# Gated cross-attention with a mixture of experts on eight cores: reordered rows, heads, value blocks, front and end, and all keys from one fp32 matmul

## The chip, the cores and the metric

One Trainium2 chip, all 8 of its cores. Each core computes 4 of the 32 batches by itself; nothing is exchanged. The time is device microseconds (us) of the slowest core.

## The reference

`x` is [32, 56, 128], the context [32, 1500, 96]. There are 16 heads of 8, and 8 experts with 512 hidden units of which each token uses 2.

```python
x = x + tanh(g_xattn[0]) * cross_attention(layernorm(x), ctx_768, ctx_768)  # 56 queries, 1500 keys per batch
x = x + tanh(g_ffn[0]) * moe(layernorm(x))
# cross_attention: softmax((q Wq + bq)(ctx Wk + bk)^T / sqrt(8)) (ctx Wv + bv), per head, then Wo, bo
# moe: softmax gates, the top 2 of 8 kept and normalised; gelu(x W1 + b1) W2 + b2 per expert, summed by gate
```

## The kernel before

The program is written out by hand in five instruction streams (TensorE, VectorE, ScalarE, GpSimd, SyncE), which meet only at semaphores. Each engine takes its own stream in order. A core goes through its 4 batches (b = 0 to 3) one behind the other.

Keys. `key_job(b, g)` projects 500 keys (g = 0 to 2) of the context, which lies transposed in `ctxT[b % 2]` with a row of ones for the bias. For batches 0 and 1 that is one fp32 matmul (L1010, two records in the trace). For batches 2 and 3 it is three matmuls in the reduced type float32r: ScalarE rounds the context to `ctx_h` (`round_ctx`, at CTX_STEPS), GpSimd subtracts to get `ctx_l` (`ctx_low`), and `wk_h x ctx_h + wk_l x ctx_h + wk_h x ctx_l` are summed in PSUM (L1016, L1017, L1019). ScalarE copies the result out to `key_full`, GpSimd splits it into `key_h` and `key_l`, and SyncE's DMAs lay `key_h`, `key_l` and `key_h` again one below the other into `keys`, for each group of four heads.

Maxima. The softmax needs each query's maximum before it starts. `max_job(b, i)` is one float32r matmul 128 x 500 on TensorE (L1037, into one of three banks of `prep_ps`) and one `reduce_max` on VectorE (L755). A batch has 21: i = 0 to 11 for the first half of the heads, i = 12 to 20 for the second. Behind the last of each half VectorE (`spread_maxima`) makes `neg_max` and its diagonal `max_diag` (512 or 384 wide), and TensorE transposes it with a matmul against ones, `row_job(b, n)` (L1046, bank `misc_ps`). ScalarE (L640; VectorE in batch 0, L778) copies that row into `q_quad`, as a further row of the contraction, so that the score matmuls subtract the maximum themselves.

Values. `value_job(b, g)` is four fp32 matmuls (L1056, 8 records), read by ScalarE.

Scores. The stream has 96 units `u`, 24 steps for each batch. A unit is a pair of score matmuls (L1092, 97 x 224) into one of three banks of `scores_ps`, and one exponential on ScalarE (L704) into one of SLOTS x 2 places of `prob`. After every GROUP-th unit (6) `value_unit` weighs the values of the last GROUP units in a block (L1105, 8 records a unit, 48 a group), and adds into `pv_ps`.

Order around the change. Between the units TensorE does the jobs of a table, `steps[b, step]`, and the other engines take their part of the same table in the same order. It is made from constants: MAX_STEPS[b] has the steps at which the next maximum is computed (for the next batch), ROW_LAG how many steps behind the last maximum of a half its row comes, KEY_STEPS and VALUE_STEPS where keys and values of later batches are projected; ACC_STEP, HEADS_STEP, PROJECT_STEP and TOKENS_STEP take the attention of the first two batches (tile 0 of tokens) through normalisation, Wo, the residual and the second layernorm during batch 2; logits, gates and the first seven hidden blocks follow in batch 3. FRONT is the list of jobs ahead of the first unit. When a row is due it is put ahead of the other jobs of its step:

```python
                    if i in (FIRST_MAXES - 1, NM - 1):
                        late = STEPS * b + step + ROW_LAG
                        steps[late // STEPS, late % STEPS].insert(0, ("row", nb, int(i == NM - 1)))
```

Most jobs of the stream (keys, values, rows, acc, heads, project, tokens, logits, gates, biases) go through one bank, `misc_ps`. Each waits until the job ahead of it in that bank has been read (`claim`, with `bank_wait` from `read_of`): a row waits for `k_full_ready` if a key stands ahead of it, a key behind a row waits for `rows_placed`.

The end. Behind the last unit come the last value group, the last hidden block of tile 0, and tile 1's heads, Wo (project), residual, tokens and logits, with expert products of tile 0 (`second`, L1191, one 0.87 us block for each expert) between them; then hidden and second blocks of tile 1, to the store of the output.

Of the kernel before, what the change touches and what calls it, by code (L numbers as in the profile page):

```python
# [48 lines left out]
def gated_xattn_moe(nc, x, ctxT_in, key_in, query_in, later_in, W1, W2, out):  # L49
# [47 lines left out]
    SPREAD = (5, 6, 7, 8, 10, 11, 12, 13, 15, 16, 17, 18, 19, 21, 22, 23)
    MAX_STEPS = {0: (0, 1, 2, 3, 4, 5, 6, 7, 8, 10, 11, 12, 13, 15, 16, 17, 18, 19, 21, 22, 23),
                 1: (0, 1, 2, 3, 4) + SPREAD, 2: (0, 1, 2, 3, 4) + SPREAD, 3: (0, 1, 2, 3, 4, 5, 6)}
    ROW_LAG = 2  # L100
# [6 lines left out]
    CTX_STEPS = (6, 9, 12)  # L107
# [4 lines left out]
    with ExitStack() as stack:  # L112
# [360 lines left out]
        def _(pool):  # L473
# [143 lines left out]
        def _(act):  # L617
# [80 lines left out]
            for u, (b, t, n) in enumerate(units):  # L698
# [7 lines left out]
                if b + 2 < B and step in CTX_STEPS:  # L706
                    round_ctx(b + 2, CTX_STEPS.index(step))
# [33 lines left out]
        def _(dve):  # L741
# [579 lines left out]
```

## Time and profile before

| what | value |
|---|---|
| median of 3 runs | 142.79 us (142.77 to 144.78) |
| the profiled execution | 142.4 us |
| its span, slowest core (core 6) | 140.2 us |
| spans of the 8 cores | 139.3 to 140.2 us |
| granted clock of TensorE, every core | 1.000 |

The span goes from the first to the last instruction of a core; the execution's own time has 2.2 us more around it. A row of a timeline gives start, length, engine, line and operation, what is written and read, and in square brackets how long the engine was idle ahead of it and what released it. Successive matmuls overlap: how long one occupies TensorE is read from the difference of two starts, not from its length.

### The profile page before, as it was taken

To read this page: it belongs to the slowest core of one execution; us is meant where nothing else is said; L and a number is where in the kernel's file an instruction comes from. 1 tells how busy PE (TensorE), PEld (TensorE's weight loads), DVE (VectorE), ACT (ScalarE), POOL (GpSimd) and SP (SyncE) were. 2 spreads that over 40 slices of the span, in tenths; PEclk is the share of its full clock that TensorE was granted. 3 is DMA by queue.
4 is the path that set the end of the run, shared out by engine and by line. 5 is a ranking of instruction groups with operands and counts; after the bars stand their busy time and mean duration, and the time that the engine had idled before them with its cause. 6 is when DMAs were issued, how large, how long until landed. Compare 5 with 4: busy or idle time off the path is not lost.

```text
span 140.1 us, 3737 instructions; the slowest of 8 cores (139.3 to 140.2 us)
## 1 busy us (share of the span) xinstructions
PE 127.2 (91%) x1478; PEld 107.7 (77%) x1478; DVE 90.5 (65%) x197; ACT 82.9 (59%) x172; POOL 56.2 (40%) x74
## 2 busy tenths in 40 slices
PE   6889987989998999997987979897999979999993
PEld 3237846978877987886875868786998969999992
DVE  5626998859866767357797647778843454577442
ACT  3176453859867779777764646875646792336400
POOL 5239979877948824963950200004000002400000
PEclk9999999999999999999999999999999999999999
DMA  4883579999950799300499989990000000000000
GB/s 104 173 248 93 130 133 247 231 230 231 218 150 7 163 194 226 80 5 0 84 204 226 203 213 304 299 319 22 0 5 0 5 0 0 5 2 16 0 0 16
DMA packets 5343, 16.75 MB, mean 120 GB/s; under 512 B 1231, under 2 KB 2476, under 8 KB 5326
## 3 DMA queue, kind: packets, MB, share of 16 engines
q1 hardware_dynamic: 5038, 16.25, 48.6%
q10 hardware_dynamic: 288, 0.27, 0.7%
q8 instruction: 11, 0.18, 0.6%
q14 instruction: 6, 0.05, 0.1%
HBM read 7.15 MB, written 0.11 MB: 52 GB/s over the span
## 4 chain that ended last, share of the span: by engine, by line
PE 72%; DVE 16%; issue 3%; DMA 3%; ACT 3%; SPq 1%; ACTq 0%
PE pv_ps L1105 14%; PE prep_ps L1037 12%; PE scores_ps L1092 11%; PE prep_ps L1191 10%; DVE part_max L755 9%; PE misc_ps L1056 5%; PE prep_ps L1175 5%; PE scores_ps L1175 5%; DMA ctx_gelu<-ctxT_dram 3%; DVE max_diag L768 3%; PE misc_ps L1046 2%; PE scores_ps L1010 1%; PE pv_ps L1010 1%; ACT key_full L632 1%; DVE neg_max L763 1%
## 5 line engine op out<-in xcount | busy, mean ns | idle before, releaser
L755 DVE TENSOR_REDUCE part_max<-prep_ps 128x1 f32<-128x500 f32 x84 | 52.7, 673 | 20.5 <-PE prep_ps L1037 20.1
L704 ACT ACTIVATE prob_all<-scores_ps 125x448 f32<-125x448 f32 x96 | 47.0, 547 | 17.6 <-PE scores_ps L1092 17.3
L1092 PE MATMUL scores_ps<-q_quad,keys 97*125 97x224 f32 x192 | 37.0, 281 | 0.5 <-DVE q_quad L778 0.5
L1092 PEld LDWEIGHTS scores_ps<-q_quad,keys 97*125 97x125 f32 x192 | 32.4, 188 | 4.4 <-issue 1.1
L1037 PE MATMUL prep_ps<-key_h,q_h 128*128 128x500 f32 x84 | 35.0, 428 | 0.4 <-DVE q_h L921 0.4
L1105 PE MATMUL pv_ps<-prob_all,val_gelu 125*17 125x112 f32 x768 | 21.5, 260 | 0.0
L1037 PEld LDWEIGHTS prep_ps<-key_h,q_h 128*128 128x128 f32 x84 | 15.7, 190 | 4.5 <-issue 2.9
L1105 PEld LDWEIGHTS pv_ps<-prob_all,val_gelu 125*17 125x17 f32 x768 | 17.5, 97 | 1.8
L540 POOL TENSOR_TENSOR key_l<-key_full,key_h 128x500 fp32r<-128x500 f32 x12 | 15.0, 1254 | 3.1 <-ACT key_full L632 2.4
L528 POOL TENSOR_TENSOR key_h<-key_full,zero 128x500 fp32r<-128x500 f32 x9 | 9.7, 1074 | 5.9 <-ACT key_full L632 5.9
L477 POOL TENSOR_TENSOR var_eps<-mean_var,ln_eps_c 112x1 f32<-112x1 f32 (+1 forms) x3 | 0.6, 193 | 27.8 <-DVE mean_var L745 27.8
L513 POOL TENSOR_TENSOR lexp<-euler,logit 112x8 f32<-112x8 f32 x2 | 3.3, 1652 | 20.8 <-DVE logit L841 20.8
L550 POOL TENSOR_TENSOR ctx_l<-ctx_gelu,ctx_h 97x500 fp32r<-97x500 f32 x6 | 7.6, 1259 | 7.4 <-ACT ctx_h L649 7.4
L1056 PE MATMUL misc_ps<-query_w,ctx_gelu 97*125 97x128 f32 x72 | 9.6, 275 | 0.9 <-DVE x2T L825 0.8
L1056 PEld LDWEIGHTS misc_ps<-query_w,ctx_gelu 97*125 97x125 f32 x72 | 8.9, 187 | 1.6 <-DVE x2T L825 1.0
L891 DVE SCALAR_TENSOR_TENSOR x_out<-prep_ps,gates_all,x_out 112x128 f32<-112x128 f32 x16 | 5.6, 348 | 5.7 <-PE prep_ps L1191 5.6
L654 ACT ACTIVATE val_gelu<-misc_ps 125x512 f32<-125x512 f32 x9 | 5.4, 599 | 5.6 <-PE misc_ps L1056 5.6
L1175 PE MATMUL prep_ps<-x2T,w 128*128 128x112 f32 x64 | 8.6, 277 | 0.0
L899 DVE TENSOR_TENSOR ctx_gelu<-prep_ps,later 128x448 f32<-128x448 f32 x8 | 5.0, 625 | 5.4 <-PE prep_ps L1175 5.3
L503 POOL TENSOR_TENSOR q_quad<-q_mix,query_w 96x224 fp32r<-96x224 f32 x16 | 8.5, 555 | 0.0
L1175 PEld LDWEIGHTS prep_ps<-x2T,w 128*128 128x128 f32 x64 | 7.8, 191 | 0.3 <-issue 0.2
L1191 PE MATMUL prep_ps<-w,ctx_gelu 128*112 128x128 f32 x64 | 8.0, 274 | 0.0
(121 smaller groups left out, 163.1 us busy)
## 6 DMA issues: line engine op xcount, KB each, us to landing
keys<-key_h SPq DMA_DIRECT2D x28, 187.5 KB, 4.5
w<-W_dram SPq DMA_DIRECT2D x8, 512.0 KB, 10.3
keys<-key_l SPq DMA_DIRECT2D x14, 187.5 KB, 4.3
ctx_gelu<-ctxT_dram SPq DMA_DIRECT2D x3, 562.5 KB, 6.3
ctx_gelu<-ctxT_dram SPq DMA_DIRECT2D x3, 187.5 KB, 4.4
keys<-key_h SPq DMA_DIRECT2D x4, 125.0 KB, 2.3
keys<-key_h SPq DMA_DIRECT2D x4, 62.5 KB, 2.0
keys<-key_l SPq DMA_DIRECT2D x2, 125.0 KB, 2.4
```

Source lines behind the costliest of these rows:

```text
L503: last = nc.gpsimd.tensor_tensor(out=q_quad[b % 2][0:3 * QR, g].rearrange("p (h q) -> p h q", q=NQ), in0=q_mix[:, g:g + 1, tokens].to_broa ...
L528: nc.gpsimd.tensor_tensor(out=key_h[b % 2][:, GT * g:GT * g + GT].rearrange("c t p -> c (t p)"), in0=key_full[:, i % NG], in1=zero[:].to_b ...
L540: nc.gpsimd.tensor_tensor(out=key_l[b % 2][:, tiles].rearrange("c t p -> c (t p)"), in0=key_full[:, i % NG], in1=key_h[b % 2][:, tiles].re ...
L550: nc.gpsimd.tensor_tensor(out=ctx_l[:, i % 2], in0=ctxT[b % 2][:, GT * g:GT * g + GT].rearrange("c t p -> c (t p)"), in1=ctx_h[:, i % 2].b ...
L704: nc.scalar.activation(prob_of(u), scores_ps[0:KP, u % BANKS, 0:HALF], ACT.Exp, scale=SCALE).then_inc(exp_done, 1)
L755: nc.vector.reduce_max(part_max[:, m, g:g + 1], max_bank(b, i)[:, 0:CK], AX_X).then_inc(max_reduced, 1)
L1037: mm(max_bank(b, i)[:, 0:CK], q_h[b % 2][:].rearrange("p h q -> p (h q)")[:, m * P:(m + 1) * P], key_h[b % 2][:, GT * g:GT * g + GT], star ...
L1056: last = mm(bank[0:KP, t * D:(t + 1) * D], ctxT[b % 2][:, GT * g + t], wv_rows, start=True, stop=True)
L1092: last = mm(scores_ps[0:KP, u % BANKS, (g % 2) * QN:(g % 2 + 1) * QN], keys[0:KS, b % 2, g, t], q_quad[b % 2][0:KS, g], start=True, stop=True)
L1105: last = mm(pv_ps[VW * j:VW * j + VC, r * PQ:(r + 1) * PQ], val[b % 2][:, t, J * r + j, :], prob_of(u)[:, j * PQ:(j + 1) * PQ], start=(t = ...
L1175: last = mm(bank[:, sl * TP:(sl + 1) * TP], w1[:, e, sl * P:(sl + 1) * P], x2T[:, t * TP:(t + 1) * TP], start=True, stop=True)
L1191: last = mm(second_bank(k), gelu[t][:, e, sl * TP:(sl + 1) * TP], w2[:, e, sl * D:(sl + 1) * D], start=(sl == 0), stop=(sl == SL - 1))
```

## The change

- GROUP goes from 6 to 8 units and SLOTS from 7 to 6.
- Keys of batches 2 and 3 are projected by the same fp32 matmul as those of 0 and 1. `round_ctx`, `ctx_low`, the split weights, their tiles and semaphores go.
- FRONT: the key (1, 1) goes ahead of the maximum (0, 10), the value block (1, 0) ahead of the first row, and the value block (1, 1) is added behind it; both have banks of their own.
- MAX_STEPS: in batches 0 to 2 two maxima stand at step 12 and two at step 17, none at step 18, and in batches 1 and 2 none at step 5. ROW_LAG goes from 2 to 3.
- HEADS, PROJECT and TOKENS go from steps 5, 7, 13 to 6, 10, 16.
- The end: two expert blocks ahead of tile 1's heads, six ahead of its first hidden block.

```diff
-    SLOTS = 7
+    SLOTS = 6
-    GROUP = 6
+    GROUP = 8
...
-             ("max", 0, 7), ("max", 0, 8), ("key", 1, 0), ("max", 0, 9), ("max", 0, 10), ("key", 1, 1),
-             ("max", 0, 11), ("key", 1, 2), ("max", 0, 12), ("max", 0, 13), ("row", 0, 0), ("value", 1, 0),
-             ("max", 0, 14)]
+             ("max", 0, 7), ("max", 0, 8), ("key", 1, 0), ("max", 0, 9), ("key", 1, 1), ("max", 0, 10),
+             ("max", 0, 11), ("key", 1, 2), ("max", 0, 12), ("max", 0, 13), ("value", 1, 0), ("row", 0, 0),
+             ("value", 1, 1), ("max", 0, 14)]
...
+    NEXT = (6, 7, 8, 10, 11, 12, 12, 13, 15, 16, 17, 17)
+    MAX_STEPS = {0: (0, 1, 2, 3, 4, 5) + NEXT + (19, 21, 22, 23), 1: (0, 1, 2, 3, 4) + NEXT + (19, 21, 22, 23),
+                 2: (0, 1, 2, 3, 4) + NEXT + (19, 21, 22, 23), 3: (0, 1, 2, 3, 4, 5, 6)}
+    ROW_LAG = 3
     KEY_STEPS = (9, 14, 20)
-    VALUE_STEPS = {0: (None, 2, 6), 1: (2, 5, 11), 2: (9, 14, 20)}
-    ACC_STEP, HEADS_STEP, PROJECT_STEP, TOKENS_STEP = 3, 5, 7, 13
+    VALUE_STEPS = {0: (None, None, 5), 1: (2, 5, 11), 2: (9, 14, 20)}
+    ACC_STEP, HEADS_STEP, PROJECT_STEP, TOKENS_STEP = 3, 6, 10, 16
-    CTX_STEPS = (6, 9, 12)
...
-                if b < 2:
-                    mm(bank[:, 0:CK], wk_rows, ctxT[b % 2][:, GT * g:GT * g + GT], start=True, stop=True
-                       ).then_inc(k_projected, 1)
-                else:
-                    i = NG * (b - 2) + g
-                    pe.wait_ge(wk_l_ready, 1)
-                    pe.wait_ge(ctx_h_ready, i + 1)
-                    mm(bank[:, 0:CK], wk_h[:], ctx_h[:, i % 2], start=True, stop=False)
-                    mm(bank[:, 0:CK], wk_l[:], ctx_h[:, i % 2], start=False, stop=False)
-                    pe.wait_ge(ctx_l_ready, i + 1)
-                    mm(bank[:, 0:CK], wk_h[:], ctx_l[:, i % 2], start=False, stop=True).then_inc(k_projected, 1)
+                elif g == 0:
+                    pe.wait_ge(ctx_loaded[b % 2], 16 * ((b + 1) // 2))
+                mm(bank[:, 0:CK], wk_rows, ctxT[b % 2][:, GT * g:GT * g + GT], start=True, stop=True
+                   ).then_inc(k_projected, 1)
...
             transpose_acc(1)
+            second(0)
+            second(1)
             transpose_heads(1)
-            second(0)
+            second(2)
             project(1)
-            second(1)
-            second(2)
             second(3)
+            second(4)
             transpose_tokens(1)
-            second(4)
+            second(5)
             make_logits(1)
             for e in range(NE):
                 hidden(1, e)
-                if e + 5 < NE:
-                    second(e + 5)
+                if e + 6 < NE:
+                    second(e + 6)
```

VectorE's order at the end follows: `add_expert` 0 and 1 stand around `copy_headsT`, the others one place later each.

TensorE before, batch 0 from the value group at step 18 to the row (1, 0) at step 21. L1092 are scores, L1105 the value group, L1037 maxima, L1016 to L1019 the split key, L1046 the row:

```order
L1105 MATMUL pv_ps<-prob_all,val_gelu 17x112 x24
L1037 MATMUL prep_ps<-key_h,q_h 128x500
L1092 MATMUL scores_ps<-q_quad,keys 125x224 x2
L1037 MATMUL prep_ps<-key_h,q_h 128x500
L1092 MATMUL scores_ps<-q_quad,keys 125x224 x2
L1016 MATMUL misc_ps<-ctx_h,wk_h 128x500
L1017 MATMUL misc_ps<-ctx_h,wk_l 128x500
L1019 MATMUL misc_ps<-ctx_l,wk_h 128x500
L1092 MATMUL scores_ps<-q_quad,keys 125x224 x2
L1046 MATMUL misc_ps<-max_diag,ones_r 128x512
```

The same engine in the changed kernel, from the value group at step 16 to the unit behind the key at step 20. L1046 are now scores, L1059 the value group, L991 maxima, L1000 the row, L972 the key:

```order
L1059 MATMUL pv_ps<-prob_all,val_gelu 17x112 x32
L991 MATMUL prep_ps<-key_h,q_h 128x500
L1046 MATMUL scores_ps<-q_quad,keys 125x224 x2
L991 MATMUL prep_ps<-key_h,q_h 128x500 x2
L1046 MATMUL scores_ps<-q_quad,keys 125x224 x4
L991 MATMUL prep_ps<-key_h,q_h 128x500
L1046 MATMUL scores_ps<-q_quad,keys 125x224 x2
L1000 MATMUL misc_ps<-max_diag,ones_r 128x512
L972 MATMUL misc_ps<-ctx_gelu,key_w 128x500
L1046 MATMUL scores_ps<-q_quad,keys 125x224 x2
```

Between the group and the row there were two maxima, three scores and a key; now there are four maxima (the fourth belongs to the next half) and four scores, and the key stands directly behind the row, in the same bank.

TensorE before, batch 2 from the unit ahead of the last maximum of the batch's stream to the project job (L1124 heads, L1130 project):

```order
L1092 MATMUL scores_ps<-q_quad,keys 125x224 x2
L1037 MATMUL prep_ps<-key_h,q_h 128x500
L1124 MATMUL misc_ps<-key_w,heads 128x112
L1092 MATMUL scores_ps<-q_quad,keys 125x224 x2
L1105 MATMUL pv_ps<-prob_all,val_gelu 17x112 x24
L1037 MATMUL prep_ps<-key_h,q_h 128x500
L1092 MATMUL scores_ps<-q_quad,keys 125x224 x2
L1046 MATMUL misc_ps<-max_diag,ones_r 128x384
L1037 MATMUL prep_ps<-key_h,q_h 128x500
L1130 MATMUL misc_ps<-later,headsT 112x128
```

The changed kernel at the same place (L1078 heads, L1000 the row (2, 1)):

```order
L991 MATMUL prep_ps<-key_h,q_h 128x500
L1046 MATMUL scores_ps<-q_quad,keys 125x224 x4
L991 MATMUL prep_ps<-key_h,q_h 128x500
L1078 MATMUL misc_ps<-key_w,heads 128x112
L1046 MATMUL scores_ps<-q_quad,keys 125x224 x2
L1000 MATMUL misc_ps<-max_diag,ones_r 128x384
L991 MATMUL prep_ps<-key_h,q_h 128x500
L1046 MATMUL scores_ps<-q_quad,keys 125x224 x2
L1059 MATMUL pv_ps<-prob_all,val_gelu 17x112 x32
```

The value group stood between heads and the row; now it stands behind the row, and project has moved three steps on.

VectorE in the changed kernel there (L715 a maximum, L756 and L764 the normalisation, L773 the copy that frees the bank behind heads):

```order
L756 RECIPROCAL den_inv<-misc_ps 112x16
L764 TENSOR_TENSOR heads<-misc_ps,den_inv 112x8x8 x2
L715 TENSOR_REDUCE part_max<-prep_ps 128x1
L723 TENSOR_REDUCE neg_max<-part_max 128x3
L728 TENSOR_TENSOR max_diag<-neg_max,key_w 128x384
L715 TENSOR_REDUCE part_max<-prep_ps 128x1
L773 COPY headsT<-misc_ps 128x112
```

Before, two maxima stood between the normalisation and `neg_max`, and the copy of `headsT` followed `max_diag` directly; now one of the two stands ahead of the normalisation, and the copy has a further maximum ahead of it.

## Rows read from the trace of the kernel before

**Rows 1.** The page, TensorE's part of the engine table.
```profile
PE 127.4 (91%) x1478; PEld 108.2 (77%) x1478; DVE 90.4 (65%) x197; ACT 82.7 (59%) x172; POOL 56.2 (40%) x74
```

**Rows 2.** Timeline of TensorE, batch 0, steps 18 to 21: start, length (us).
```profile
38.21 0.40 PE L1092 MATMUL scores_ps<-q_quad,keys 97*125 97x224 f32 x2
38.54 1.34 PE L1105 MATMUL pv_ps<-prob_all,val_gelu 125*17 125x112 f32 x48
39.82 0.49 PE L1037 MATMUL prep_ps<-key_h,q_h 128*128 128x500 f32 x1
40.15 0.38 PE L1092 MATMUL scores_ps<-q_quad,keys 97*125 97x224 f32 x2
40.36 0.40 PE L1037 MATMUL prep_ps<-key_h,q_h 128*128 128x500 f32 x1
40.60 0.38 PE L1092 MATMUL scores_ps<-q_quad,keys 97*125 97x224 f32 x2
40.82 0.39 PE L1016 MATMUL misc_ps<-ctx_h,wk_h 97*128 97x500 f32 x1
...
41.49 0.37 PE L1092 MATMUL scores_ps<-q_quad,keys 97*125 97x224 f32 x2
42.68 0.47 PE L1046 MATMUL misc_ps<-max_diag,ones_r 128*128 128x512 f32 x1 [0.81 <-DVE max_diag L768]
42.99 0.39 PE L1037 MATMUL prep_ps<-key_h,q_h 128*128 128x500 f32 x1
```

**Rows 3.** Waits: engine, line, waited for; us in total, times, longest.
```profile
PE misc_ps L1046 <- DVE max_diag L768: 3.0, 4, 0.8
...
PEld misc_ps L1046 <- ACT val_gelu L654: 1.4, 2, 0.8
...
PE misc_ps L1124 <- DVE heads L804: 1.3, 2, 0.8
...
PE misc_ps L1130 <- ACT q_quad L640: 0.8, 1, 0.8
PE misc_ps L1056 <- DVE x2T L825: 0.8, 1, 0.8
```

**Rows 4.** Chain that ended last, in the front: one fp32 key job.
```profile
18.17 0.84 PE scores_ps L1010 x2
```

**Rows 5.** Timeline of TensorE, batch 1, steps 11 and 12.
```profile
54.90 0.39 PE L1037 MATMUL prep_ps<-key_h,q_h 128*128 128x500 f32 x1
55.44 1.14 PE L1056 MATMUL misc_ps<-query_w,ctx_gelu 97*125 97x128 f32 x8
56.33 0.35 PE L1092 MATMUL scores_ps<-q_quad,keys 97*125 97x224 f32 x1
```

**Rows 6.** Timeline of VectorE behind the value group of rows 2.
```profile
40.35 1.26 DVE L755 TENSOR_REDUCE part_max<-prep_ps 128x1 f32<-128x500 f32 x2 [0.99 <-PE prep_ps L1037]
...
41.84 0.69 DVE L768 TENSOR_TENSOR max_diag<-neg_max,key_w 128x512 fp32r<-128x512 f32 x1
43.41 1.85 DVE L755 TENSOR_REDUCE part_max<-prep_ps 128x1 f32<-128x500 f32 x3 [0.88 <-PE prep_ps L1037]
```

**Rows 7.** Timeline of ScalarE at the same place.
```profile
43.19 0.58 ACT L640 ACTIVATE q_quad<-misc_ps 1x512 fp32r<-1x512 f32 x1 [0.47 <-PE misc_ps L1046]
```

**Rows 8.** Timeline of VectorE, batch 2, steps 0 to 6.
```profile
69.04 2.43 DVE L755 TENSOR_REDUCE part_max<-prep_ps 128x1 f32<-128x500 f32 x4 [0.96 <-PE prep_ps L1037]
...
71.67 0.35 DVE L804 TENSOR_TENSOR heads<-misc_ps,den_inv 112x64 f32<-112x64 f32 x2
71.94 1.25 DVE L755 TENSOR_REDUCE part_max<-prep_ps 128x1 f32<-128x500 f32 x2
...
73.90 0.26 DVE L813 COPY headsT<-misc_ps 128x112 f32<-128x112 f32 x1
```

**Rows 9.** Timeline of TensorE at the end: project and tokens of tile 1.
```profile
116.04 0.38 PE L1130 MATMUL misc_ps<-later,headsT 128*112 128x128 f32 x2
...
118.88 0.26 PE L1136 MATMUL misc_ps<-key_w,xn 112*128 112x112 f32 x1
```

More of the change, by code:

```diff
@@ L88, in gated_xattn_moe @@
              ("max", 0, 3), ("max", 0, 4), ("value", 0, 1), ("max", 0, 5), ("max", 0, 6), ("value", 0, 2),
-             ("max", 0, 7), ("max", 0, 8), ("key", 1, 0), ("max", 0, 9), ("max", 0, 10), ("key", 1, 1),
-             ("max", 0, 11), ("key", 1, 2), ("max", 0, 12), ("max", 0, 13), ("row", 0, 0), ("value", 1, 0),
-             ("max", 0, 14)]
+             ("max", 0, 7), ("max", 0, 8), ("key", 1, 0), ("max", 0, 9), ("key", 1, 1), ("max", 0, 10),
+             ("max", 0, 11), ("key", 1, 2), ("max", 0, 12), ("max", 0, 13), ("value", 1, 0), ("row", 0, 0),
+             ("value", 1, 1), ("max", 0, 14)]
     FRONT_BANKS = {("key", 0, 0): "pv", ("key", 0, 1): "second", ("key", 0, 2): "third", ("value", 0, 0): "misc",
                    ("value", 0, 1): "pv", ("value", 0, 2): "third", ("key", 1, 0): "first",
-                   ("key", 1, 1): "second", ("key", 1, 2): "pv", ("value", 1, 0): "pv", ("row", 0, 0): "misc"}
+                   ("key", 1, 1): "second", ("key", 1, 2): "pv", ("value", 1, 0): "first", ("value", 1, 1): "pv", ("row", 0, 0): "misc"}
     FRONT_MAXES = 15
[L97 to L100, printed above, removed]
+    NEXT = (6, 7, 8, 10, 11, 12, 12, 13, 15, 16, 17, 17)
+    MAX_STEPS = {0: (0, 1, 2, 3, 4, 5) + NEXT + (19, 21, 22, 23), 1: (0, 1, 2, 3, 4) + NEXT + (19, 21, 22, 23),
+                 2: (0, 1, 2, 3, 4) + NEXT + (19, 21, 22, 23), 3: (0, 1, 2, 3, 4, 5, 6)}
+    ROW_LAG = 3
     KEY_STEPS = (9, 14, 20)
-    VALUE_STEPS = {0: (None, 2, 6), 1: (2, 5, 11), 2: (9, 14, 20)}
-    ACC_STEP, HEADS_STEP, PROJECT_STEP, TOKENS_STEP = 3, 5, 7, 13
+    VALUE_STEPS = {0: (None, None, 5), 1: (2, 5, 11), 2: (9, 14, 20)}
+    ACC_STEP, HEADS_STEP, PROJECT_STEP, TOKENS_STEP = 3, 6, 10, 16
     LOGITS_STEP, GATES_STEP, BIAS_STEP = 3, 18, 20
@@ L705, in _ @@
                                      ).then_inc(exp_done, 1)
-                if b + 2 < B and step in CTX_STEPS:
-                    round_ctx(b + 2, CTX_STEPS.index(step))
                 for job in jobs_after(u):
@@ L965, in _ @@
             normalise(1)
+            add_expert(0)
             copy_headsT(1)
+            add_expert(1)
             residual(1)
-            add_expert(0)
+            add_expert(2)
             norm_apply(1, 1, xn2, x1[:, 1])
-            add_expert(1)
+            add_expert(3)
             copy_tokens(1)
-            add_expert(2)
+            add_expert(4)
             for i in range(3):
                 gate(1, i)
-            add_expert(3)
-            add_expert(4)
+            add_expert(5)
             for e in range(NE):
-                if e + 5 < NE:
-                    add_expert(e + 5)
+                if e + 6 < NE:
+                    add_expert(e + 6)
                 if e % 2:
@@ L1262, in _ @@
                 hidden(1, e)
-                if e + 5 < NE:
-                    second(e + 5)
+                if e + 6 < NE:
+                    second(e + 6)
                 if e == NE - 2:
```

34 lines of the change are left out of this document (removed).

## The prediction

> **What bounds the kernel now.** I read the page's engine table first: TensorE is busy for 127.4 of 140.2 us [rows 1]. A share says nothing of where the other time lies, so next comes TensorE's timeline between two value groups [rows 2], as differences between starts, since ends are pipelined. A score unit (2 matmuls, L1092) takes 0.22 us of the queue, a maximum (L1037) 0.23 to 0.24, a group of 48 records at L1105 1.28. Everything is back to back until 41.49; then the row transposition (L1046) comes 1.19 us after a score unit that needs 0.22. So the queue is dense, and what can be won is its work and about ten holes. The view of waits names them [rows 3]: TensorE waits for VectorE's `max_diag` 3.0 us over four rows, for `heads` 1.3, for ScalarE's copy of a row 0.8, for `x2T` 0.8. By starts each hole is some 0.15 larger (the one in [rows 2] is 0.97, its idle 0.81), because the matmuls ahead are still draining. TensorE works strictly in order, so I follow its queue and price each edit by what TensorE does and what it then waits for. The clock is not a term: it is granted in full.
>
> **Work on TensorE.**
> Value groups: 48 records last 1.34, one 0.26 (ending [rows 2]), so they start every (1.34 - 0.26)/47 = 0.023 us. 48 need 1.10, but the group takes 1.28, the score ahead of it 0.33 where 0.22 is usual, the maximum behind it 0.33 where 0.24 is: 0.38 us of overhead a group. With groups of 8 there are 12 for 16: -4 x 0.38 = **-1.5**.
> Keys of batches 2 and 3: the three rounded matmuls take 0.67 (40.82 to 41.49 in [rows 2]), others up to 0.02 more; take 0.69. The fp32 matmul that takes their place exists already, for batches 0 and 1, at 0.84 [rows 4]. 6 x 0.15 = **+0.9**. The Trainium skill (FP8 and Floating Point Precision, section TensorE Precision Notes) says that true fp32 goes through the array in four passes. Three reduced passes against four would make it 0.92, or +1.4 for the six, 0.5 more than the row; the row has this very shape, so it stands.
> The block ("value", 1, 1) goes into the front, beside the wait for the first row. One block takes 0.89 (55.44 to 56.33 [rows 5]): **-0.9**.
> What leaves ScalarE and GpSimd (6 roundings, 6 subtractions, the split weights) is hidden in the main, since TensorE doesn't wait there; only in batch 1 do roundings crowd out the copy that the value block needs: 54.90 to 55.44 is 0.30 over a maximum's 0.24 [rows 5], with smaller ones around it. Between -0.3 and -1.0; I take **-0.6**.
> Front: the maximum (0, 10) now stands behind an fp32 key (0.84), directly ahead of (0, 11), so VectorE reduces the two in a row. The first row, and all behind it, comes 0 to 0.6 later; I take **+0.4**.
>
> **Rows, first half: three places (step 20 of batches 0, 1, 2).** Before [rows 2, 6]: from the first maximum after the group (39.82) VectorE starts its reduction 0.53 later, ends the second at 41.61 and the diagonal at 42.53, and the row starts at 42.68, 0.15 behind it: 2.86. Now three maxima lie between group and row, (9), (10), (11). Three in a row last 1.85, not 1.26 [rows 6]: the row can't start before 2.86 + 0.59 = 3.45. TensorE has until it 0.33 + 3 maxima x 0.24 + 4 scores x 0.22 = 1.93. It waits 1.52, not 0.97: three times +0.55. So the third step of lag doesn't pay: the key that used to fill 0.67 ahead of the row has gone behind it, and the work of two more steps is less than one reduction more.
> And a second wait opens. The key (in batch 2 the value block) now follows the row directly, on the same bank `misc`, and must wait for ScalarE to have read the row: the copy starts at 43.19, 0.51 after the row, lasts 0.58 [rows 7], and 0.15 to release makes 1.24; the row itself takes 0.31 (42.68 to 42.99). Hole: 0.93, three times. Nothing hides it: behind the key stand the score units, and ScalarE and VectorE run dry. In batch 2 the copy of `x2T` now goes ahead of the two last reductions, +0.2. Together 1.65 + 2.8 + 0.2 = **+4.6**. From both sides: 0 if both waits were hidden, +5.5 if ScalarE's copy stands behind a late exponential each time.
>
> **Rows, second half, and the output's first steps.** Batch 0: the row (0, 1) waited for ScalarE's copy of the value block just ahead (half of the 1.4 in [rows 3]): -0.7, gone behind the group of 8. But the key at the next step waits for VectorE's copy of the row: +0.4. **-0.3**.
> Batch 1: the row (1, 1) comes without a group ahead of it: **+0.2**.
> Batch 2: before, holes at heads and at project, 0.5 and 0.81 idle, 1.6 by starts [rows 3]. Now `heads` is ready as before, 3.66 after the first of the four maxima (69.04 - 0.53; normalised at 72.02, + 0.15) [rows 8], and TensorE is there at 3.2 (0.33, 5 maxima, 6 scores and four transposes of about 0.35): 0.45. Behind it comes the row (2, 1), with no group between, and it needs the bank that `headsT` is copied from. VectorE still has a reduction (ends at 4.1), the two steps of the diagonal (0.8), another reduction (0.6) and the copy (0.26) to do: released at 5.9, TensorE there at 4.0: 1.9. Then project waits 0.4 for the copy of a value block. 2.75 for 1.6: **+1.1**.
> The value block that waited for `x2T` [rows 3] no longer does, since tokens goes behind a group: **-1.0**.
> Batch 3: the row (3, 1) gets 5 maxima ahead and no group between. The row is ready at 2.86 + 3 x 0.59, less 0.15 for the narrower diagonal, 4.5; TensorE is there at 3.05 (0.33, 4 maxima, 7 scores, the logits' 0.2): 1.4 for 1.0: **+0.4**.
> Doubled maxima (steps 12 and 17): three banks let TensorE run ahead of VectorE, which reduces one in 0.59 where a step costs TensorE 0.45; then it waits. At step 12 of batch 0 `bo_gated` is in its queue too, in batch 2 the residual: **+0.7** (0 to 1.2).
>
> **End.** Before, one hole of 1.0 at heads (0.8 idle, the longer of the two in [rows 3]). Two experts now fill it. But from project (116.04) to tokens (118.88) [rows 9] 2.7 us pass on VectorE and GpSimd, and three experts just covered them; two cover 1.97, so 0.75 of it comes back. Later six hidden blocks follow each other without an expert between, and GELU on ScalarE may cost 0.3. Net **0**, -0.4 to +0.4.
>
> **Sum**: -1.5 + 0.9 - 0.9 - 0.6 + 0.4 + 4.6 - 0.3 + 0.2 + 1.1 - 1.0 + 0.4 + 0.7 + 0 = **+4.0**. The profiled execution took 142.4 (span 140.2), so 146.4; the median of the runs, 142.79, is 0.4 above it: **146.8 us**, +2.8%. A measurement of this kernel tells about 2% from no change.
>
> **Rivals.**
> A. Only the longer wait is real, the read-back is not: ScalarE's copy runs earlier than I think. For it: ScalarE is idle there. Against: 0.51 from row to copy is latency, with ScalarE idle too [rows 7]. 4.0 - 2.8: 144.0 us.
> B. Other side: the lag of three steps works. If VectorE has the diagonal done when TensorE arrives, at the three places and in batch 2, the +4.6 and +1.1 become 0 and the shorter queue decides: 4.0 - 5.7 = -1.7, 141.1 us. It decides once the waits there grow by less than 1.7 in all. Against it: VectorE starts idle behind the group, 0.53 late, and 3 x 0.59 + 0.92 don't fit into 1.93.
> C. Larger groups starve the others: 1.7 us without a new maximum or score, 11 times, each giving back 0.2 as a late exponential or reduction. For it: VectorE waits 0.9 to 1.0 behind a group already [rows 6, 8]. Against: that hasn't held TensorE up. 149.0 us.
> D. Fp32 keys cost 0.92: 147.3 us. The Trainium skill's rule above would say so; the row of 0.84 speaks against it.
>
> **How the numbers follow.** Mine 0.71, A 0.11, B 0.05, C 0.09, D 0.04. The uncertain terms (waits, front, doubled maxima, end) add to about 1.3 either way: 145.5 to 148.1 for mine. Towards A and C the range goes to **144.2 to 148.6**; B is left out. Slower by over 2% means above 145.65: mine for the greater part (0.60), C and D: 0.73. Within 2%: the rest of mine, A, most of B: 0.23. Faster by over 2%: 0.04.
>
> **What would show it.** In the changed trace: groups of 64 records, 1.65 to 1.7 between starts; key L972 on `misc` at 0.84; the three 512-wide rows with a wait of about 1.4 for `max_diag`, the key or value block behind each with 0.8 for `q_quad`; the row (2, 1) waiting for `headsT`, not the diagonal; no hole at (0, 1) or `x2T`; the end as long as before. Rows that start less than 3 us after the first maximum behind their group, or keys that follow them without a hole, would make the forecast wrong.

## The result, and the profile after

| | forecast | measured |
|---|---|---|
| median | 146.8 us (144.2 to 148.6) | 156.86 us (4 runs, 155.63 to 158.06) |
| ratio to before (142.78) | 1.028 | 1.0874 [1.0713, 1.1035] |
| profiled execution, and span of its slowest core | 146.4, 144.2 | 155.63, 153.8 |

Slower, as forecast, but by three times as much; the time lies outside the range. Ratios are taken from the fast executions of each kernel alone (here 155.63 and 155.94, mean 155.8), without those that took over 1.5% more than the fastest or in which a whole die was slower than the other.

The first view to read is that of the cores; its columns are in its first line.

```profile
core: us from the first to the last instruction, mean granted TensorE clock
core 0: 147.3 us, clock 0.977
...
core 4: 149.4 us, clock 0.965
core 5: 153.8 us, clock 0.933
```

Before, all cores lay within 0.9 us at a clock of 1.000. Now they spread over 6.5 us, and the longer ones have, in the main, the lower clock. As an estimate, which takes TensorE to be what everything waits for, the lower level took (1 - 0.977) x 147.3 = 3.4 us of core 0 and (1 - 0.933) x 153.8 = 10.3 us of core 5. Without them 143.9 and 143.5 remain, 0.3 to 0.7 below the forecast span. So the forecast's sum is close to this kernel at full clock, and what it lacks is the clock. Where it falls is in the page, in 40 slices, in tenths of full speed (before, only nines):

```profile
PEclk9999999999978999985796999879699999999999
```

TensorE's timeline on core 5 at the place that answers to [rows 2]:

```profile
36.23 1.73 PE L1059 MATMUL pv_ps<-prob_all,val_gelu 125*17 125x112 f32 x64
37.89 0.50 PE L991 MATMUL prep_ps<-key_h,q_h 128*128 128x500 f32 x1
...
39.60 0.38 PE L1046 MATMUL scores_ps<-q_quad,keys 97*125 97x224 f32 x2
41.35 0.47 PE L1000 MATMUL misc_ps<-max_diag,ones_r 128*128 128x512 f32 x1 [1.37 <-DVE max_diag L728]
42.49 1.10 PE L972 MATMUL misc_ps<-ctx_gelu,key_w 97*128 97x500 f32 x2 [0.67 <-ACT q_quad L611]
...
44.19 0.65 PE L991 MATMUL prep_ps<-key_h,q_h 128*128 128x500 f32 x1
44.64 0.60 PE L1046 MATMUL scores_ps<-q_quad,keys 97*125 97x224 f32 x2
...
46.01 2.37 PE L1059 MATMUL pv_ps<-prob_all,val_gelu 125*17 125x112 f32 x64
48.31 0.50 PE L991 MATMUL prep_ps<-key_h,q_h 128*128 128x500 f32 x1
```

The group of 64 takes 1.66 by starts, the row comes 1.75 behind a score unit that needs 0.22 (hole 1.53), the key 1.14 behind a row that needs 0.31 (hole 0.83). Then, with nothing to wait for, a maximum takes 44.64 - 44.19 = 0.45 where it took 0.24, and the next group 2.30 for 1.66. The same stretches as windows: us, then the busy time of PE, PEld, DVE, ACT and POOL, the granted clock, the DMA share and GB/s.

```profile
36.00:40.00 4.00, 3.98 (x79) 3.30 (x77) 2.25 (x4) 2.34 (x6) 2.27 (x2) 1.00 0.97 231
40.00:44.00 4.00, 1.98 (x8) 1.19 (x8) 1.72 (x4) 1.70 (x4) 0.00 (x0) 1.00 0.10 29
44.00:47.40 3.40, 3.40 (x41) 2.94 (x43) 2.04 (x3) 2.18 (x5) 3.02 (x3) 0.50 0.02 5
47.40:60.00 12.60, 12.57 (x170) 10.92 (x163) 7.49 (x13) 8.62 (x18) 5.06 (x8) 1.00 0.86 185
64.00:67.90 3.90, 2.06 (x13) 1.46 (x11) 3.30 (x6) 2.37 (x5) 0.34 (x1) 1.00 0.00 0
67.90:74.60 6.70, 6.47 (x49) 4.89 (x53) 2.04 (x3) 2.83 (x6) 3.66 (x4) 0.50 0.07 15
...
81.50:84.90 3.40, 3.40 (x60) 2.90 (x62) 0.68 (x1) 1.02 (x2) 0.00 (x0) 0.50 1.00 206
```

The reader is to see the pattern: a piece in which TensorE is busy for only half (1.98 of 4.00, 2.06 of 3.90), with the holes in it, then a piece at 0.50, the lower level of 1.2 GHz, in which it is busy nearly throughout. (In the second pattern the clock falls at 67.9, just before the second hole ends at 68.13.) The penalty therefore falls on the work behind the hole and not on the hole, and no row of waits lists it. Core 5 has five such pieces, 20 us in all; core 0 has two, core 1 three. The first begins on every core between 42.2 and 44.9 us, behind the first pair of holes.

Not every pair does this. Of the three pairs the first and the third (behind the rows at 41.35 and 97.08 on core 5) brought the clock down on all eight cores, the second (66.99) on cores 2, 3, 5 and 6 only. Core 0 has its second pair at 66.58 and 67.73, inside a stretch at full clock:

```profile
42.20:45.60 3.40, 3.40 (x10) 2.23 (x10) 0.68 (x1) 1.42 (x3) 0.96 (x1) 0.50 0.00 0
...
60.00:93.00 33.00, 26.70 (x374) 21.58 (x372) 21.47 (x43) 19.24 (x40) 9.87 (x13) 1.00 0.60 151
```

The other pieces stand behind the row (2, 1), on cores 2, 3, 5 and 6, and about the row (3, 1), on all but core 0.

TensorE's share of busy time (90%, before 91% [rows 1]) hides the lower clock, since slow matmuls count as busy: 138.2 us for 1472 records against 127.4 for 1478. How many pieces a core gets also differs between executions of this one program: the slowest core has 0.933 where the program took 155.63 and 155.94 us, and 0.923 or 0.924 where it took 157.61 to 158.06.

The waits answer to [rows 3]:

```profile
PE misc_ps L1000 <- DVE max_diag L728: 4.2, 3, 1.4
...
PE misc_ps L1000 <- DVE headsT L773: 1.5, 1, 1.5
```

Three rows that wait 1.4 each for the diagonal, for four with 0.6 to 0.8 before, and a new wait for `headsT`; ahead of the jobs behind the rows the timelines have [0.67 <-ACT q_quad], three times.

### The profile page after: what moved, and what is told of

Its sections match the earlier page's. It is cut to its first block, busy times and chain, and to the rows that moved or that the text cites. A ratio compares the mean times of both kernels' runs of the same rounds, so it can differ in the third digit from the quotient of the medians.

```text
span 153.7 us, 3701 instructions; the slowest of 8 cores (147.3 to 153.8 us)
## 1 busy us (share of the span) xinstructions
PE 138.0 (90%) x1472; PEld 114.8 (75%) x1472; DVE 89.4 (58%) x197; ACT 80.9 (53%) x166; POOL 48.3 (31%) x66
## 4 chain that ended last, share of the span: by engine, by line
PE 75%; DVE 15%; DMA 3%; ACT 2%; issue 2%; SPq 1%; POOL 0%
PE pv_ps L1059 15%; PE prep_ps L991 12%; PE scores_ps L1046 11%; DVE part_max L715 8%; PE prep_ps L1145 8%; PE prep_ps L1129 5%; PE misc_ps L1010 5%; PE scores_ps L1129 5%; PE misc_ps L972 4%; DMA ctx_gelu<-ctxT_dram 3%; PE misc_ps L1000 2%; DVE max_diag L728 2%; PE scores_ps L972 2%; ACT q_quad L611 1%; PE pv_ps L1010 1%
## 5 line engine op out<-in xcount | busy, mean ns | idle before, releaser
L715 DVE TENSOR_REDUCE part_max<-prep_ps 128x1 f32<-128x500 f32 x84 | 53.4, 673 | 33.7 <-PE prep_ps L991 33.1
L1046 PE MATMUL scores_ps<-q_quad,keys 97*125 97x224 f32 x192 | 41.5, 311 | 0.5 <-ACT val_gelu L616 0.5
L1046 PEld LDWEIGHTS scores_ps<-q_quad,keys 97*125 97x125 f32 x192 | 35.6, 205 | 7.5 <-issue 3.7
L991 PE MATMUL prep_ps<-key_h,q_h 128*128 128x500 f32 x84 | 36.2, 454 | 0.6 <-DVE q_h L881 0.4
L1059 PE MATMUL pv_ps<-prob_all,val_gelu 125*17 125x112 f32 x768 | 23.5, 280 | 0.0
L1059 PEld LDWEIGHTS pv_ps<-prob_all,val_gelu 125*17 125x17 f32 x768 | 20.0, 106 | 2.1 <-ACT prob_all L666 0.4
L991 PEld LDWEIGHTS prep_ps<-key_h,q_h 128*128 128x128 f32 x84 | 16.4, 203 | 4.5 <-issue 2.2
L1000 PE MATMUL misc_ps<-max_diag,ones_r 128*128 128x512 f32 (+1 forms) x8 | 3.8, 479 | 6.9 <-DVE max_diag L728 4.2
L1129 PE MATMUL prep_ps<-x2T,w 128*128 128x112 f32 x64 | 9.4, 295 | 0.0
L1129 PEld LDWEIGHTS prep_ps<-x2T,w 128*128 128x128 f32 x64 | 8.7, 208 | 0.3 <-issue 0.2
L972 PE MATMUL misc_ps<-ctx_gelu,key_w 97*128 97x500 f32 x12 | 7.3, 691 | 1.6 <-ACT q_quad L611 1.4
L1129 PE MATMUL scores_ps<-x2T,w 128*128 128x112 f32 x64 | 7.9, 277 | 0.0
```

What stands on the lines that cost most here:

```text
L715: nc.vector.reduce_max(part_max[:, m, g:g + 1], max_bank(b, i)[:, 0:CK], AX_X).then_inc(max_reduced, 1)
L972: mm(bank[:, 0:CK], wk_rows, ctxT[b % 2][:, GT * g:GT * g + GT], start=True, stop=True).then_inc(k_projected, 1)
L991: mm(max_bank(b, i)[:, 0:CK], q_h[b % 2][:].rearrange("p h q -> p (h q)")[:, m * P:(m + 1) * P], key_h[b % 2][:, GT * g:GT * g + GT], star ...
L1046: last = mm(scores_ps[0:KP, u % BANKS, (g % 2) * QN:(g % 2 + 1) * QN], keys[0:KS, b % 2, g, t], q_quad[b % 2][0:KS, g], start=True, stop=True)
L1059: last = mm(pv_ps[VW * j:VW * j + VC, r * PQ:(r + 1) * PQ], val[b % 2][:, t, J * r + j, :], prob_of(u)[:, j * PQ:(j + 1) * PQ], start=(t = ...
L1129: last = mm(bank[:, sl * TP:(sl + 1) * TP], w1[:, e, sl * P:(sl + 1) * P], x2T[:, t * TP:(t + 1) * TP], start=True, stop=True)
```

## The experiments

**e1_fill.** Theory 1 says that the clock falls because of TensorE's holes. If so, the lower stretches must go when the holes are filled, although every wait stays. The filling is matmuls on constants, written into a score bank that the next score unit overwrites; nothing of the computation is left out.

```diff
+            def keep_busy(u, count):
+                pe.wait_ge(exp_done, u + 1 - BANKS + 1)
+                for i in range(count):
+                    mm(scores_ps[:, (u + 1) % BANKS, 0:TOK], ones_r[:], q_round[:], start=True, stop=True)
...
+                    if job[0] == "row":
+                        keep_busy(u, {(1, 0): 13, (2, 0): 13, (3, 0): 13, (2, 1): 14, (3, 1): 10}.get(job[1:], 0))
+                    if job in (("key", 2, 2), ("key", 3, 2), ("value", 3, 2)):
+                        keep_busy(u, 6)
+                    if job == ("heads",):
+                        keep_busy(u, 3)
                     do(job)
```

> The changed kernel with matmuls on constants (ones against the rounded queries, 128x224, results thrown away) put into TensorE's queue where it waits: 13 ahead of each 512-wide row of batches 1 to 3, 6 between that row and the key or value block behind it, 3 ahead of heads, 14 ahead of row (2,1), 10 ahead of row (3,1). Order and waits stay. Theory 1 (the holes have the length that was forecast, and the rest of the loss is the lower granted clock that follows idle stretches): the granted clock is 1.0 or nearly so on all cores, all spans lie near 144, the time at 146 to 147 us. Theory 2 (fp32 keys or groups of 8 lower the clock, idle stretches have nothing to do with it): clock 0.92 to 0.98 as in the changed kernel, 155 to 158 us.

Measured: 146.83 us (146.72 to 146.99), ratio 1.0254 [1.02, 1.0308], spans 144.2 to 145.1, all eight clocks 1.000, and no lower than 0.999 in the other three executions. TensorE's timeline, core 1:

```profile
38.19 0.49 PE L991 MATMUL prep_ps<-key_h,q_h 128*128 128x500 f32 x1
...
40.21 1.71 PE L998 MATMUL scores_ps<-q_round,ones_r 128*128 128x224 f32 x13
41.76 0.40 PE L1006 MATMUL misc_ps<-max_diag,ones_r 128*128 128x512 f32 x1
42.00 0.82 PE L998 MATMUL scores_ps<-q_round,ones_r 128*128 128x224 f32 x6
42.83 1.10 PE L972 MATMUL misc_ps<-ctx_gelu,key_w 97*128 97x500 f32 x2
...
43.98 0.40 PE L991 MATMUL prep_ps<-key_h,q_h 128*128 128x500 f32 x1
44.22 0.38 PE L1052 MATMUL scores_ps<-q_quad,keys 97*125 97x224 f32 x2
44.44 0.40 PE L991 MATMUL prep_ps<-key_h,q_h 128*128 128x500 f32 x1
```

The row still starts 3.57 us behind the first maximum (3.46 in the changed kernel), the key 1.07 behind the row. Nothing useful happens earlier, TensorE even does more, and the kernel is 9.0 us faster than the changed one's 155.8 (10.0 by the medians): behind the key a maximum takes 0.24 again. This shows the cause, and gives the changed kernel's time at full clock: within 0.1 us of the forecast.

**e2_key_first.** Which of the reorderings makes the holes? Here the row of step 20 goes behind the key (in batch 2 the value block), as in the kernel before; everything else stays as changed.

```diff
-                        steps[late // STEPS, late % STEPS].insert(0, ("row", nb, int(i == NM - 1)))
+                        rows_due.append((late, ("row", nb, int(i == NM - 1))))
...
+        for late, job in rows_due:
+            steps[late // STEPS, late % STEPS].insert(len(steps[late // STEPS, late % STEPS]) if late % STEPS == 20 else 0, job)
```

> The changed kernel with the row of step 20 put behind the key or value block of that step instead of ahead of it (three places). Theory 1: the wait for the read-back (0.84 each) goes and the wait for the diagonal falls from 1.53 to about 0.7, so 5.0 us less at full clock; the clock stays at 1.0 at these three places, and can still fall at rows (2,1) and (3,1). Spans of cores at full clock near 139, the slowest core 139 to 143, the time 141 to 145 us. Theory 2: the clock is as low as in the changed kernel (0.93 on the slowest core) and the time is 150 us or more.

Measured: 145.20 us (144.85 to 145.33), ratio 1.0136 [1.0081, 1.019]; spans 140.3 to 143.5, clocks 0.976 to 1.000. Moving one job by one place, three times, gives back 10.6 us of the 155.8 (11.7 by the medians). At the three places TensorE now waits once, 0.85 by starts on core 1 (idle 0.68 in the row), for ScalarE's copy of the key or value block ahead of it, and no core's clock falls there. The waits' own length is some 4 us of it: core 5, at full clock throughout, took 140.3, where all cores of e1 took 144.2 or more. What is left of the lower clock, one or two pieces on seven of the eight cores, begins at 72.9 to 74.8 us, behind heads and the row (2, 1), and at 97.0 to 98.7, about the row (3, 1) and its hole. The longest span is 0.5 above what was expected, the time 0.2. Core 7, by windows:

```profile
36.00:50.00 14.00, 13.32 (x192) 11.13 (x191) 9.51 (x18) 9.76 (x21) 8.44 (x10) 1.00 0.68 152
72.00:80.00 8.00, 6.46 (x85) 5.19 (x85) 3.19 (x7) 2.71 (x6) 0.00 (x0) 0.79 0.92 207
96.00:103.00 7.00, 5.90 (x83) 5.07 (x82) 4.24 (x15) 2.92 (x7) 1.65 (x1) 0.76 0.01 2
```

**e6_before_key_behind_row.** The other way round: the kernel before, with its rounded keys and groups of 6, gets only the pair of holes.

```diff
-    KEY_STEPS = (9, 14, 20)
-    VALUE_STEPS = {0: (None, 2, 6), 1: (2, 5, 11), 2: (9, 14, 20)}
+    KEY_STEPS = (9, 14, 21)
+    VALUE_STEPS = {0: (None, 2, 6), 1: (2, 5, 11), 2: (9, 14, 21)}
...
+        for b in range(3):
+            row, top, block = steps[b, 21]
+            steps[b, 21] = [row, block, top]
```

> The kernel before (groups of 6, split keys, two steps of lag) with the key or value block of step 20 put directly behind the row of step 21, three places. So it gets the changed kernel's pair of holes without its fp32 keys or groups of 8. Theory 1: holes of about 1.65 and 0.85 instead of 0.97; +1.5 each, 4.5 us at full clock (span 144.7), and the granted clock falls behind these places, so 148 to 154 us. Theory 2 (the pair of holes isn't enough): clock 1.0 on all cores, 147.3 us.

Measured: 152.82 us (152.69 to 153.87), ratio 1.0675 [1.0608, 1.0743]; spans 146.3 to 150.6, clocks 0.954 to 0.988. TensorE's timeline, core 1:

```profile
42.31 0.47 PE L1049 MATMUL misc_ps<-max_diag,ones_r 128*128 128x512 f32 x1 [1.49 <-DVE max_diag L771]
43.45 0.79 PE L1019 MATMUL misc_ps<-ctx_h,wk_h 97*128 97x500 f32 x1 [0.67 <-ACT q_quad L643]
```

The window with the second hole and what comes behind it, on the same core:

```profile
42.50:46.00 3.50, 2.83 (x8) 2.21 (x8) 0.48 (x1) 1.25 (x3) 0.23 (x1) 0.56 0.03 7
```

The pair alone costs 9 to 10 us, of which its own length explains three times (1.49 + 0.67) less what stood at those places before, about 4. Neither fp32 keys nor groups of 8 are needed. Here too not every pair brings the clock down: the first does on five cores (1, 2, 3, 4 and 7), the second and the third on four each.

**e3_before_fp32_keys.** A rival for the clock: fp32 matmuls themselves. The kernel before, with the fp32 key for batches 2 and 3, the roundings and `wk_h`, `wk_l` gone.

```diff
-                    mm(bank[:, 0:CK], wk_h[:], ctx_h[:, i % 2], start=True, stop=False)
-                    mm(bank[:, 0:CK], wk_l[:], ctx_h[:, i % 2], start=False, stop=False)
-                    pe.wait_ge(ctx_l_ready, i + 1)
-                    mm(bank[:, 0:CK], wk_h[:], ctx_l[:, i % 2], start=False, stop=True).then_inc(k_projected, 1)
...
+                mm(bank[:, 0:CK], wk_rows, ctxT[b % 2][:, GT * g:GT * g + GT], start=True, stop=True
+                   ).then_inc(k_projected, 1)
...
```

> The kernel before with the keys of batches 2 and 3 from one fp32 matmul and the splitting taken out, nothing else. Forecast terms: +0.9 for the matmuls, -0.3 to -1.0 for ScalarE's relief, so 142.5 to 143.4 us at clock 1.0. Theory 2 (fp32 keys lower the clock): clock under 1.0 on several cores and 145 us or more.

Measured: 143.66 us (142.72 to 143.87, 10 runs), ratio 1.0018 [0.9976, 1.0061], clocks 0.999 and 1.000 in the profiled execution. In six of the others one or two cores show 0.988, as in the kernel before. The median is 0.3 above the range that was expected, but the kernel before took 143.19 beside it. The rival is out, and the term (+0.9 - 0.6) lies inside the interval.

**e4_before_group8.** The kernel before with larger groups alone.

```diff
-    SLOTS = 7
+    SLOTS = 6
...
-    GROUP = 6
+    GROUP = 8
```

> The kernel before with GROUP 8 and SLOTS 6, nothing else. Forecast term: -1.5 for four groups fewer. The second row of batch 2 loses the group between heads and itself, as in the changed kernel: up to +1.8 there; the first rows keep the key ahead of them. 141.5 to 144.5 us, clock 1.0 except perhaps behind heads and row (2,1). Theory 2 (groups of 8 lower the clock): clock under 1.0 at many places, 147 us or more.

Measured: 151.16 us (149.93 to 152.62), ratio 1.0521 [1.0418, 1.0624]. The expectation missed twice. Cores 0, 3, 4 and 7 kept their clock at 1.000 and still took 142.5 to 142.9, where they took 139.3 to 140.1 before. The overhead of 4 groups should be saved (-1.5), but in the old order of jobs TensorE's holes grow: on core 0 the view of waits has 5.7 for `max_diag` instead of 3.0, 1.2 for `x2T` instead of 0.8 and a new 1.1 for `headsT`, with 0.4 less at project some 4 us in all. The worst in TensorE's timeline, core 0:

```profile
96.19 0.59 PE L1092 MATMUL scores_ps<-q_quad,keys 97*125 97x224 f32 x4
99.00 0.41 PE L1046 MATMUL misc_ps<-max_diag,ones_r 128*128 128x384 f32 x1 [2.22 <-DVE max_diag L768]
```

It was 0.8 [rows 3]. Core 0 kept its clock behind even this hole, by windows:

```profile
96.00:99.50 3.50, 1.28 (x11) 1.08 (x10) 2.88 (x9) 1.63 (x5) 1.65 (x1) 1.00 0.00 0
99.50:103.00 3.50, 3.50 (x82) 3.21 (x81) 1.61 (x6) 1.36 (x3) 0.00 (x0) 1.00 0.00 0
```

The other four fell to 0.50 at 74 to 76 and at 100 to 102 us (means of 0.954 to 0.977), with spans of 145.8 to 148.6; in the other three executions all eight cores fell (0.954 to 0.988). The change's edits are thus no sum of parts: groups of 8 pay only with steps that are laid out for them.

**e7_fill_but_first_hole.** As e1, but the 13 matmuls ahead of the three 512-wide rows left out again: one hole of 1.5 us stays at each, followed by filling instead of the second hole.

```diff
-                        keep_busy(u, {(1, 0): 13, (2, 0): 13, (3, 0): 13, (2, 1): 14, (3, 1): 10}.get(job[1:], 0))
+                        keep_busy(u, {(2, 1): 14, (3, 1): 10}.get(job[1:], 0))
```

> The filled kernel of the first run without the matmuls ahead of the three rows of the first half: the holes of 1.53 are idle again, those behind the rows, at heads, row (2,1) and row (3,1) stay filled. The waits' lengths don't change. If one such hole is enough, the clock falls at some of the three places and the time lies between 147 and 153 us; if it takes the second hole as well, clock 1.0 and 146.8 us as with all filled. I expect the second, since the kernel before has holes of 0.97 there at clock 1.0 and groups of 8 alone gave 1.24 there at clock 1.0.

Measured: 149.51 us (148.91 to 151.42), ratio 1.0429 [1.0344, 1.0513]. I had expected full clock; that missed. Four cores kept 1.000 (144.2 to 144.9), two had one lower piece (145.7, 145.8), two had two (147.1). Core 4, which fell, and after it core 0, which did not, in the same stretches:

```profile
38.00:42.10 4.10, 2.68 (x17) 2.16 (x16) 2.97 (x6) 2.44 (x5) 0.00 (x0) 0.99 0.34 107
42.10:45.50 3.40, 3.40 (x11) 2.37 (x10) 0.96 (x2) 1.56 (x3) 1.22 (x2) 0.50 0.00 0
```

```profile
38.00:42.10 4.10, 2.71 (x18) 2.19 (x18) 3.22 (x6) 2.54 (x5) 0.20 (x1) 1.00 0.52 139
42.10:45.50 3.40, 3.40 (x49) 2.61 (x53) 1.85 (x3) 2.33 (x5) 1.63 (x2) 1.00 0.00 0
```

Ahead, the same busy time to 0.03 us; behind, 11 records against 49. So a single hole of 1.5 us can be enough and mostly is not: the clock fell behind it on cores 4 and 6 at the first place, 1 and 5 at the second, 4 and 6 at the third, in 6 of 24 cases. Behind the pair of 1.5 and 0.8 it fell in 20 of 24 in the changed kernel and in 13 of 24 in e6. Each piece costs 1.2 to 1.5 us here (144.5 to 145.7 to 147.1).

**e8_before_end.** The kernel before with the new order at the end alone: experts 0 and 1 ahead of `transpose_heads`.

```diff
-            transpose_heads(1)
             second(0)
-            project(1)
             second(1)
+            transpose_heads(1)
             second(2)
+            project(1)
             second(3)
-            transpose_tokens(1)
             second(4)
+            transpose_tokens(1)
+            second(5)
```

> The kernel before with the end of the changed one alone (two experts ahead of heads, six ahead of the first hidden block). Forecast term 0, -0.4 to +0.4: the 1.0 at heads goes, 0.7 comes at tokens, a little at GELU. By the starts in the changed kernel's trace (accumulator's transposes to the last expert's end 23.74 against 24.0) -0.3: 142.4 to 142.8 us beside 142.8.

Measured: 143.10 us (12 runs, 142.47 to 144.56), ratio 1.0025 [0.9984, 1.0066]: nothing, as the forecast said of the end.

**e5_rows_later.** If the cause is waits that stand too close behind their producers, the changed kernel's own savings should appear once the rows go where VectorE has them done, with the key and heads work ahead of them.

```diff
-    ROW_LAG = 3
-    KEY_STEPS = (9, 14, 20)
-    VALUE_STEPS = {0: (None, None, 5), 1: (2, 5, 11), 2: (9, 14, 20)}
-    ACC_STEP, HEADS_STEP, PROJECT_STEP, TOKENS_STEP = 3, 6, 10, 16
+    ROW_STEPS = (22, 8)
+    KEY_STEPS = (10, 14, 20)
+    VALUE_STEPS = {0: (None, None, 5), 1: (2, 5, 11), 2: (10, 14, 20)}
+    ACC_STEP, HEADS_STEP, PROJECT_STEP, TOKENS_STEP = 3, 6, 12, 16
...
-                        late = STEPS * b + step + ROW_LAG
-                        steps[late // STEPS, late % STEPS].insert(0, ("row", nb, int(i == NM - 1)))
+                        late = STEPS * b + (ROW_STEPS[1] if i == NM - 1 else ROW_STEPS[0])
+                        rows_due.append((late, ("row", nb, int(i == NM - 1))))
...
+        for late, job in rows_due:
+            steps[late // STEPS, late % STEPS].insert(0, job)
```

> The changed kernel with the first half's rows at step 22 (two steps behind the last key or value block, not directly ahead of it), the second half's at step 8 behind the group of 8, keys of step 9 and the value block of step 9 in batch 2 at step 10, project at step 12. Theory 1: at the three rows the holes of 1.53 + 0.84 become 0 to 0.3 at the unit that reads the row, the 1.77 at row (2,1), 0.5 at project and 0.9 of 1.36 at row (3,1) go, no stretch at the lower clock remains. Spans near 134, the time 135.5 to 138 us, faster than both kernels. Theory 2 (groups of 8 or fp32 keys lower the clock by themselves): clock under 0.98 on several cores and over 139 us.

Measured: 138.62, 138.70, 139.97 and 140.02 us, and 157.86 with cores 4 to 7 at a clock of 0.826 to 0.900, which the ratio leaves out; ratio 0.9735 [0.9669, 0.9801], spans 135.8 to 138.2 and clocks 0.999 and 1.000 in the first four. It beats both kernels: 2.65% under the kernel before, though whether by more than 2% is just not settled, and 11% under the changed one. It is some 2 us above the expectation, since holes stay that I had thought closed. TensorE's timeline, core 7:

```profile
39.44 1.01 PE L975 MATMUL misc_ps<-ctx_gelu,key_w 97*128 97x500 f32 x2
...
41.13 0.50 PE L1003 MATMUL misc_ps<-max_diag,ones_r 128*128 128x512 f32 x1
...
41.91 0.40 PE L994 MATMUL prep_ps<-key_h,q_h 128*128 128x500 f32 x1
42.82 0.45 PE L1049 MATMUL scores_ps<-q_quad,keys 97*125 97x224 f32 x2 [0.51 <-ACT q_quad L614]
```

The row waits no longer, and maxima and score units lie between it and the key, but the score unit that reads its copy now comes too early, 0.68 by starts, three times.

## Why the prediction was wrong

**The step that failed** is one sentence of its first part: "The clock is not a term: it is granted in full." It was read from the kernel before, where it held in the profile, and carried over to a kernel whose holes I was about to forecast at 1.5 and 0.9 us in a row. None of the rivals has a clock in it. In its place the runs showed: with the holes filled 146.83, without filling 155.8 (156.86 in the median), so the clock costs 9.0 us (10.0). Of the Trainium skill, TensorE: Matmul & The Clock Gate, the section "A second HAM failure mode: psum-queue depth-cycling" would have made this a rival: it says of another kernel that short idles between groups of matmuls, if they come often enough, set the clock swinging between its two levels, and that what is lost is lost in those swings. The rows above agree with it (two holes, then 0.50, then 1.00 again), though here the same holes did it on some cores and not on others.

**The terms that it did work out held, but for the front.** By starts, core 5:

| term | forecast | measured |
|---|---|---|
| group of 64 | 1.65 to 1.7 | 1.66 |
| fp32 key | 0.84 | 0.84 (e5: 0.46 + 0.60 - 0.22) |
| first maximum to row | 3.45 | 3.46 |
| hole ahead of the 512-wide row | 1.52 | 1.53 |
| hole ahead of the key behind it | 0.93 | 0.83, and the key 0.10 longer |
| heads | 0.45 | 0.44 |
| row (2, 1), waiting for `headsT` | 1.9 | 1.77 |
| project | 0.4 | 0.50 |
| row (3, 1) | 1.4 | 1.36 |
| row (1, 1) | 0.2 | 0.19 |
| key behind the row (0, 1) | 0.4 | 0.35 |
| tokens at the end | 0.75 | 0.69 |
| end as a whole | 0 | -0.27 (e8: +0.25% [-0.16, +0.66]) |
| front | +0.4 | 0 |

That the time at full clock came within 0.1 us of the forecast is in part luck. Front and end came out 0.7 us under their terms together, so others must have cost as much more; no run separates them. And by spans the agreement is less close: the slowest core of e1 took 145.1, the forecast said 144.2.

The row that settles the largest of the terms, the hole ahead of the row, is VectorE's, and answers to [rows 6]:

```profile
38.42 1.85 DVE L715 TENSOR_REDUCE part_max<-prep_ps 128x1 f32<-128x500 f32 x3 [1.62 <-PE prep_ps L991]
40.31 0.17 DVE L723 TENSOR_REDUCE neg_max<-part_max 128x4 f32<-128x12 f32 x1
40.51 0.69 DVE L728 TENSOR_TENSOR max_diag<-neg_max,key_w 128x512 fp32r<-128x512 f32 x1
```

Three reductions where there were two, started 0.53 behind the first maximum, end at 40.27, the diagonal at 41.20, the row at 41.35. ScalarE answers to [rows 7] with the same latency of 0.51:

```profile
41.86 0.58 ACT L611 ACTIVATE q_quad<-misc_ps 1x512 fp32r<-1x512 f32 x1 [1.10 <-PE misc_ps L1000]
```

**The front** missed by its 0.4: from the key (1, 0) to the first row 4.70 us pass in both traces (16.71 to 21.41 before, 16.65 to 21.35 after). The pair of reductions came later as forecast, but the first diagonal took 0.76 instead of 1.12, which paid for it. What made it shorter was not tried.

**The rivals.** A (no read-back wait) is refuted by the second hole, B (the lag of three works) by the first, D by the key's 0.84. C gave 149.0 and was the one nearest to the measured time, which says nothing for it: it spoke of starved exponentials behind each group, and with the holes filled the same groups of 8 leave 146.83, not 149.0. e4 shows that larger groups do harm in the old order, by holes.

**What stays open**: why, with the same holes, the clock falls on one core and not on another (the second pair of the changed kernel, e6, e7, and e4, where it stayed behind a hole of 2.2), and what the terms cost that have no row in the table.

## What to carry to other kernels

Price a TensorE hole twice: by its own length, and by what the matmuls behind it take at half the clock if it falls. In the profiled executions here a hole of 0.85 us alone left the clock up (e2), one of 1.5 cost 1.2 to 1.5 us more in 6 of 24 cases (e7), a pair of 1.5 and 0.8 did so in 20 of 24 (the changed kernel) and 13 of 24 (e6), and the slowest core sets the time. The remedy is to put independent jobs between producer and consumer, or, where none is left, matmuls on constants. And when a forecast says that holes grow, "the clock is granted in full" is no longer a fact of the profile but an assumption about the new kernel, and belongs among the rivals.

## What the runs showed of the hardware that was not expected

Work that is thrown away made a kernel faster: 84 filling matmuls on each core, 9 us less.

The lower level halves the pace of matmuls without waits: a maximum of 500 columns 0.45 instead of 0.24 us, a group of 64 that is partly in such a stretch 2.30 instead of 1.66; VectorE's reductions there take 0.68 (2.04 for 3 in the window from 44.00), as elsewhere. The Trainium skill (TensorE: Matmul & The Clock Gate, section Back-to-back issue gap) gives the gap of isolated matmuls as columns over the clock, at full clock with 2.5 ns more; worked out from it, an estimate, 500 columns take 0.42 and 0.21 us. The trace agrees, with some 0.03 more each, and not with the 131 ns that the same section has for matmuls of 512 columns in a sustained stream.

Even the kernel before is not free of it. In e8, whose front is that of before, the first row has two smaller holes, and on core 4 the clock falls behind them:

```profile
21.06 0.47 PE L1047 MATMUL misc_ps<-max_diag,ones_r 128*128 128x512 f32 x1 [0.89 <-issue]
...
23.11 0.50 PE L1093 MATMUL scores_ps<-q_quad,keys 97*125 97x224 f32 x2 [0.47 <-DVE q_quad L778]
23.41 0.65 PE L1038 MATMUL prep_ps<-key_h,q_h 128*128 128x500 f32 x1
```

```profile
23.40:26.80 3.40, 3.40 (x16) 3.14 (x15) 2.20 (x4) 1.63 (x3) 3.24 (x5) 0.50 1.04 228
```

Core 4 takes 141.1 us, cores 0 and 1 with a clock of 1.000 take 140.0. (Core 6, which has no such stretch and a mean of 0.997, takes 141.2, so the clock is not all that parts the cores.) In the 13 runs of the kernel before that stood beside e1 to e4, the six in which every core kept its clock took 141.95 to 142.63 us, the seven with a core at 0.988 took 143.19 to 144.03. In the 17 beside e5 to e8, one of 158.64 us left aside, the two groups overlap: 142.26 to 143.51 and 143.15 to 144.54. The spans are clearer: cores at 0.988 took 141.3 to 142.2, those at 0.999 or 1.000 139.3 to 140.7, but for two at 141.8 and 142.6. So the lower clock is part of the spread that the times of the kernel before show.
